# Attention 0 rebuilt around pairs of batches, attention 3 with its reciprocal by transfers, and hinted loops, in a four-layer decoder on one core

## The edit

Attention 0 takes over the two-pass form of attention 3, with two batches in the places of two heads: four pairs, unrolled, input in four transfers of two batches each, and no wait for the residual ahead of it (moe0's VectorE waits for that instead). The values are projected straight into the layout that the context product wants. The query mask is multiplied onto the reciprocal, and GpSimd scales the context with it. ScalarE copies out the outputs of one batch of a pair, VectorE those of the other. The sum of Wo's blocks stands on two groups of partitions, and VectorE forms it twice, after the maxima of the second pair.

In attention 3 the two rows of sums go by transfer into a 64 x 16 tile, the reciprocal is taken there, goes to DRAM and comes back by transfer to 32 partitions for each head. The transposes of the values and of the input stand later in the order of TensorE and ScalarE. All loops outside attention 0 are restricted to the engine that runs them and carry a hint on the jump back.

```diff
+
+def looped(e, first, end): return e.bass.Fori(first,end,engines=bass.OrderedEngineSet([e.engine]),hint_back_edge=True)
...
-def attn0(nc, K, C0T, C0N, x_nat, wqkv_d, wo_d, cond_row, condT_d):
+def attn0(nc, K, C0T, C0N, x_nat, wqk_d, wv_d, wo_d, cond_row, pc_d):
...
-            e.dma_start(wqkv[:],wqkv_d).then_inc(s_w,16)
-            e.dma_start(wor[:],wo_d).then_inc(s_w,16)
-            e.dma_start(vm[:],condT_d).then_inc(s_w,16)
-            e.dma_start(hm[32:48],cond_row.partition_broadcast(16)).then_inc(s_w,16)
-            e.dma_start(x[:],x_nat).then_inc(s_x,16)
+            for t,d in ((wqk[:],wqk_d),(wv[:],wv_d),(pc[:],pc_d)): e.dma_start(t,d).then_inc(s_w,16)
+            e.dma_start(x[:,0:4],x_nat[:,0:4]).then_inc(s_xp[0],16)
+            for hh in range(2): e.dma_start(cm[hh*64:hh*64+64],cond_row.rearrange('(n h) s -> h n s',h=2)[hh].partition_broadcast(64)).then_inc(s_cm,16)
+            for n in range(1,NP): e.dma_start(x[:,4*n:4*n+4],x_nat[:,4*n:4*n+4]).then_inc(s_xp[n],16)
+            for o in (0,64): e.dma_start(wor[o:o+16],wo_d).then_inc(s_wos,16)
+            for n in range(NP):
+                e.wait_ge(s_cs,n+1)
+                if n>=2: e.wait_ge(s_rv,n-1)
+                else: e.wait_ge(s_z,3)
+                e.dma_start(RS[0:32,n%2],CS[32:64,n%2]).then_inc(s_rs[n%2],16)
+                e.dma_start(RS[64:96,n%2],CS[96:128,n%2]).then_inc(s_rs[n%2],16)
+        def evicted(e,n):
+            if n>0:
+                for hh in range(2): e.wait_ge(s_oc[hh],n)
-            e.wait_ge(s_w,64); e.wait_ge(s_x,16); e.wait_ge(s_wos,1)
-            with e.Fori(0,8) as b:
-
-                e.wait_ge(s_hT, b)
-                for h in range(2):
-                    i=nc.tensor.matmul(psj[0:96,:],wqkv[:,h,:],x[:,b*2+h,:],start=h==0,stop=h==1)
-                i.then_inc(s_proj,1)
-                e.wait_ge(s_va, b+1)
...
+            def proj(n):
+                e.wait_ge(s_xp[n],16)
+                if n>=1: e.wait_ge(s_qk,2*n); e.wait_ge(s_mx,8*n)
+                evicted(e,4*(n-2))
+                for t in range(2):
+                    dst=(psP,psX[0])[t]
+                    for d in range(2):
+                        for hh in range(2):
+                            i=T.matmul(dst[hh*64:hh*64+64,:],wqk[:,d,t,:],x[:,(2*n+hh)*2+d,:],start=d==0,stop=d==1)
+                    i.then_inc(s_p,1)
+                if n>=1: e.wait_ge(s_v4,n)
+                    for hh in range(2):
+                        for d in range(2):
+                            u=kc*2+hh
+                            i=T.matmul(psV[:,u*16:u*16+16],x[:,(2*n+hh)*2+d,kc*128:(kc+1)*128],wv[:,d,:],start=d==0,stop=d==1)
+                i.then_inc(s_vt,1)
+            def scan(n,qc):
+                if qc==0: e.wait_ge(s_qk,n*2+2); evicted(e,4*(n-2))
+                for hh in range(2):
+                    o=hh*64; u=n*8+qc*2+hh
+                    if u>=2: e.wait_ge(s_mx,u-1)
+                    T.matmul(psX[hh][:,:],QA[o:o+34,n%2,qc*128:(qc+1)*128],KA[o:o+34,n%2,:],start=True,stop=True).then_inc(s_X,1)
+            def turn_max(n):
+                e.wait_ge(s_mx,n*8+8)
+                if n>=1: e.wait_ge(s_qm,n)
+                    i=T.transpose(psN[:,qc*128:(qc+1)*128],NM[:,qc,:],K.ident[:])
+                i.then_inc(s_nt,1)
+            def scores(n,kc):
+                if kc==0: e.wait_ge(s_qm,n+1); evicted(e,4*(n-1))
+                for hh in range(2):
+                    o=hh*64; u=n*8+kc*2+hh
+                    if u>=2: e.wait_ge(s_e,u-1)
+                    T.matmul(psE[hh][:,:],KA[o:o+34,n%2,kc*128:(kc+1)*128],QM[o:o+34,:],start=True,stop=True).then_inc(s_L,1)
+            def context(n,kc):
+                e.wait_ge(s_e,n*8+kc*2+2)
+                if kc==0:
+                    e.wait_ge(s_v4,n+1)
+                    if n>=1: e.wait_ge(s_cs,n)
+                for hh in range(2):
+                    i=T.matmul(psC[hh*64:hh*64+64,:],V4[:,n%2,kc,hh,:],PT[:,kc,hh,:],start=kc==0,stop=kc==3)
+                i.then_inc(s_c,1)
+            def outputs(n):
+                e.wait_ge(s_ct,n+1); e.wait_ge(s_e,8*min(n+2,NP)); e.wait_ge(s_mx,8*min(n+3,NP))
+                for step in range(4):
+                    bank=(psE,psX)[step%2]
+                    for hh in range(2):
+                        o=hh*64
+                        if step>=2: e.wait_ge(s_oc[hh],4*n+step-1)
+                        if step<2:
+                            for i in range(2):
+                                sc=step*2+i
+                                j=T.matmul(bank[hh][:,i*256:(i+1)*256],CT[o:o+16,n%2,sc*128:(sc+1)*128],wos[o:o+16,:],start=True,stop=True)
+                        else: j=T.matmul(bank[hh][:,:],wos[o:o+16,(step-2)*128:(step-1)*128],CT[o:o+16,n%2,:],start=True,stop=True)
+                        j.then_inc(s_o[hh],1)
+            e.wait_ge(s_w,48)
+            proj(0)
+            for qc in range(4): scan(0,qc)
+            for n in range(NP):
+                more=n+1<NP
+                if more: proj(n+1)
+                turn_max(n)
+                if n>=1: context(n-1,3)
+                scores(n,0)
+                if more: scan(n+1,0)
+                scores(n,1)
+                if more: scan(n+1,1)
+                context(n,0)
+                scores(n,2)
+                if more: scan(n+1,2)
+                context(n,1)
+                scores(n,3)
+                if more: scan(n+1,3)
+                context(n,2)
+                if n==0: e.wait_ge(s_z,5)
+                if n>=1: outputs(n-1)
+            context(NP-1,3)
+            outputs(NP-1)
+        def copy_out(e,op,n,hh,step):
+            e.wait_ge(s_o[hh],4*n+step+1)
+            b=2*n+hh; src=((psE,psX)[step%2])[hh]
+            if step<2: op(C0T[:,2*step:2*step+2,b*256:(b+1)*256],src[:,:].rearrange('p (h t) -> p h t',h=2)).then_inc(s_oc[hh],1)
+            else: op(C0N[:,b*2+step-2,:],src[:,:]).then_inc(s_oc[hh],1)
...
+            def evac_v(n):
+                e.wait_ge(s_vt,n+1)
+                if n>=2: e.wait_ge(s_c,(n-2)*4+4)
+                else: e.wait_ge(s_z,3)
+                A.activation(V4[:,n%2,:,:,0:16],psV[:,0:128].rearrange('p (k h v) -> p k h v',k=4,h=2),ACT.Copy).then_inc(s_v4,1)
+            def exps(n,kc):
+                for hh in range(2):
+                    e.wait_ge(s_L,n*8+kc*2+hh+1)
+                    if n>=1: e.wait_ge(s_c,(n-1)*4+kc+1)
+                    A.activation(PT[:,kc,hh,:],psE[hh][:,:],ACT.Exp).then_inc(s_e,1)
+            def evac_c(n):
+                e.wait_ge(s_c,n*4+4)
+                if n>=2: e.wait_ge(s_ct,n-1); e.wait_ge(s_rs[n%2],n//2*32)
+                A.activation(CS[:,n%2,:],psC[:,:],ACT.Copy).then_inc(s_cs,1)
+            act=lambda o,i: A.activation(o,i,ACT.Copy)
+            evac_v(0)
+            for n in range(NP):
+                more=n+1<NP
+                if n>=1: evac_c(n-1)
+                exps(n,0)
+                if more: evac_v(n+1)
+                for kc in range(1,4): exps(n,kc)
+                if n>=1:
+                    for step in range(4): copy_out(e,act,n-1,0,step)
+            evac_c(NP-1)
+            for step in range(4): copy_out(e,act,NP-1,0,step)
+        @b_.gpsimd
+        def _(e):
+            G.memset(V4[:],1.0).then_inc(s_z,1)
+            G.memset(RS[:],1.0).then_inc(s_z,1)
+            for n in range(NP):
+                e.wait_ge(s_rv,n+1)
+                if n>=2:
+                    for hh in range(2): e.wait_ge(s_o[hh],4*(n-1))
+                G.tensor_tensor(CT[:,n%2,:],CS[:,n%2,:],RV[:],ALU.mult).then_inc(s_ct,1)
...
+            V.memset(NM[:],0.0).then_inc(s_z,1)
+            e.wait_ge(s_w,48); e.wait_ge(s_z,3); e.wait_ge(s_cm,32)
+            def rows_q(n):
+                e.wait_ge(s_p,2*n+1)
+                V.tensor_scalar(QA[:,n%2,:],psP[:,:],pc[:,3:4],pc[:,2:3],ALU.add,ALU.mult).then_inc(s_qk,1)
+            def rows_k(n):
+                if n>=1: e.wait_ge(s_qk,n*2)
+                V.tensor_scalar(CB[:],cm[:,n,:],pc[:,0:1],pc[:,1:2],ALU.mult,ALU.add).then_inc(s_m,1)
+                e.wait_ge(s_m,n+1); e.wait_ge(s_p,2*n+2)
+                if n>=2: e.wait_ge(s_L,(n-2)*8+8)
+                V.scalar_tensor_tensor(KA[:,n%2,:],psX[0][:,:],pc[:,3:4],CB[:],ALU.add,ALU.mult).then_inc(s_qk,1)
+            def maximum(n,qc):
+                for hh in range(2):
+                    e.wait_ge(s_X,n*8+qc*2+hh+1)
+                    if n>=1 and qc==0: e.wait_ge(s_nt,n)
+                    V.tensor_reduce(NM[:,qc,hh*64+32:hh*64+33],psX[hh][:,:],AX.X,ALU.max,negate=True).then_inc(s_mx,1)
+            def rows_m(n):
+                e.wait_ge(s_nt,n+1); e.wait_ge(s_qk,n*2+2)
+                if n>=1: e.wait_ge(s_L,n*8)
+                V.tensor_tensor(QM[:],psN[:,:],QA[:,n%2,:],ALU.add).then_inc(s_qm,1)
+            def recip(n):
+                e.wait_ge(s_rs[n%2],n//2*32+32)
+                V.reciprocal(RS[:,n%2,:],RS[:,n%2,:]).then_inc(s_rc,1)
+                e.wait_ge(s_rc,n+1)
+                if n>=1: e.wait_ge(s_ct,n)
```

(105 more changed lines are left out.)

66 lines of the change are left out of this document (5 added, 61 removed).

## What the kernel has to compute

```python
xt = jnp.transpose(x, (0, 2, 1))                      # 8 x 512 x 256
q, k, v = xt @ Wq[1], xt @ Wk[1], xt @ Wv[1]          # 8 x 512 x 16
scores = jnp.einsum('bqd,bkd->bqk', q, k) / 4
scores = scores * hmask + (1.0 - hmask) * -1e+30      # hmask by key
attn = jax.nn.softmax(scores, axis=2) * vmask         # vmask by query
out = jnp.tile(attn @ v, (1, 1, 16)) @ Wo             # 8 x 512 x 256
```

```python
scores = jnp.einsum('bhqd,bhkd->bhqk', qh, qh) / jnp.sqrt(32)
logits = (scores * cmask + (1.0 - cmask) * -1e+30) * rmask
ctx = jax.nn.softmax(logits, axis=-1) @ qh
out = ctx.reshape(B, T, 256) @ Wo.T
```

## The kernel as it stood

| what | value |
| --- | --- |
| median of three runs | 6044.16 us |
| the profiled execution's own time | 6007.26 us |
| its span | 6005.7 us |
| TensorE busy, of the span | 5147.7 us (86%) |
| VectorE busy | 2923.6 us (49%) |
| ScalarE busy | 1759.1 us (29%) |
| GpSimd busy | 1980.3 us (33%) |
| granted TensorE clock, mean | 0.75 |

### One profiled run, no edit

The page is one execution under the profiler, slowest core; times in us unless marked ns, Lnnn a source line. Parts: engine busy times, 40 slices in busy tenths (PEclk is TensorE's granted clock), DMA queues, the critical chain, the costliest instruction groups (busy, mean ns, idle before and its releaser), DMA issues. The chain is left out here.

```text
span 6005.7 us, 174225 instructions
## 1 busy us (share of the span) xinstructions
PE 5147.7 (86%) x68720; PEld 3455.1 (58%) x68720; DVE 2923.6 (49%) x16663; ACT 1759.1 (29%) x7522; POOL 1980.3 (33%) x4435
## 2 busy tenths in 40 slices
PE   6799978799999999999975587888887887799988
PEld 2233654588898898899875444544444444233333
DVE  2211001378888888888876243243343343355521
ACT  2200112234444444444433122232232232233320
POOL 0010010034444444444444266566555566100000
PEclk7699998655555555555555699888998898799989
DMA  1030431000000000000000367677676777200000
GB/s 60 0 116 0 176 107 49 13 4 4 4 4 4 4 4 4 4 4 4 4 3 31 139 238 250 210 235 247 234 232 218 229 241 245 83 15 15 15 19 28
DMA packets 115693, 525.03 MB, mean 87 GB/s; under 512 B 21025, under 2 KB 33441, under 8 KB 110896
## 3 DMA queue, kind: packets, MB, share of 16 engines
q0 software_dynamic: 85632, 415.00, 20.8%
q1 hardware_dynamic: 26960, 95.00, 4.3%
q10 hardware_dynamic: 2304, 4.20, 0.2%
HBM read 485.06 MB, written 20.97 MB: 84 GB/s over the span
## 5 line engine op out<-in xcount | busy, mean ns | idle before, releaser
L858 POOL DMA_INDIRECT e_ring<-in_emb_dram,e_ix x680 | 692.7, 1019 | 488.6 <-PE e_o L902 253.7
L902 PE MATMUL e_o<-e_ring,e_dg 128*128 128x512 f32 x1360 | 662.4, 639 | 160.1 <-ACT e_dg L953 103.1
L529 PE MATMUL k_ps<-k_hl,k_wlo 128*128 128x8 f16 x16384 | 607.9, 169 | 149.8 <-ACT k_hl L605 149.4
L529 PEld LDWEIGHTS k_ps<-k_hl,k_wlo 128*128 128x128 f16 x16384 | 525.5, 105 | 234.4 <-ACT k_hl L605 167.4
L533 PE MATMUL k_ps<-k_hl,k_whi 128*128 128x16 f16 x16384 | 609.2, 175 | 19.7 <-DVE k_hl L742 7.1
L902 PEld LDWEIGHTS e_o<-e_ring,e_dg 128*128 128x128 f32 x1360 | 271.1, 205 | 519.6 <-issue 393.7
L533 PEld LDWEIGHTS k_ps<-k_hl,k_whi 128*128 128x128 f16 x16384 | 516.5, 105 | 75.0 <-DVE k_hl L742 10.9
L529 PE MATMUL g_ps<-g_hl,g_wlo 128*128 128x8 f16 x12288 | 436.7, 168 | 40.2 <-DVE g_hl L695 36.1
L533 PE MATMUL g_ps<-g_hl,g_whi 128*128 128x16 f16 x12288 | 441.5, 174 | 0.0
L858 POOL DMA_INDIRECT XT<-in_emb_dram,e_ix x344 | 350.9, 1020 | 274.3 <-issue 111.0
L953 ACT ACTIVATE e_dg<-ident,e_cf 128x128 f32<-128x128 f32 x1024 | 327.0, 390 | 343.8 <-remote 160.9
(11 more groups left out here) (298 smaller groups left out, 8820.6 us busy)
## 6 DMA issues: line engine op xcount, KB each, us to landing
m_w<-in_w_dram SPq DMA_DIRECT2D x8, 2816.0 KB, 9.8
e_ring<-in_emb_dram,e_ix POOLq DMA_INDIRECT x680
m_w<-in_w2a_dram SPq DMA_DIRECT2D x8, 1280.0 KB, 12.6
XT<-in_emb_dram,e_ix POOLq DMA_INDIRECT x344
XT<-in_xT_dram SPq DMA_DIRECT2D x1, 4096.0 KB, 12.2
a_x<-in_x_nat_dram SPq DMA_DIRECT2D x1, 4096.0 KB, 15.2
expert_rows<-m_zero SPq DMA_DIRECT2D x1, 4096.0 KB, 23.5
m_xr<-expert_rows POOLq DMA_DIRECT2D x8, 512.0 KB, 4.0
```

What stands on the lines that cost most here:

```text
L529: T.matmul(P[:,j,1,:],lo[:,kc,(m0+j)*128:(m0+j+1)*128],x[:,kc,0,:],start=(j==0 and kc==0),stop=False,skip_group_check=True)
L858: e.indirect_dma_start(ring[u%NR][k],None,emb_d,IND(ixs[:,i%2,g*4+k:g*4+k+1],0),bounds_check=4095,oob_is_err=False).then_inc(s_ga[u%NR],16)
L902: x=T.matmul(pso[i%2][:,:],dg[:,g%2,k,:],ring[u%NR][k][:,256:768],start=g==0 and k==0,stop=g==NGR-1 and k==3)
```

## A guess before measuring

TensorE was taken to bound both attentions; 6044 less 140 (attention 0), 8 (attention 3) and 8 (loop hints) gave 5888 us, between 5850 and 5945, with faster at 0.96.

## Timing with the edit

Run time went down by 2.7%.

The kernel after takes 5885.67 us (median of four runs, 5859.05 to 5900.48) against 6043.98 us before (median of four, 6036.95 to 6057.58): a ratio of 0.9731, with a 95% interval from 0.9692 to 0.977, or 158 us less. The profiled execution of after lasted 5887.32 us, close to its median; that of before lasted 6007.26 us, some 37 us under its own. So the two spans (6005.7 and 5885.7 us) differ by only 120 us, and it has to be seen where the difference lies.

What follows compares the result with a forecast made beforehand.

Steps and rivals of the forecast that it cites:

- 140 us on attention 0: Attention 0: two batches sharing TensorE end it near 156 us, 150 earlier, of which 140 us was taken as gain.
- 8 on attention 3: Attention 3: about 25 us from removing two waits, less 17 us lost to added transfers, 8 us net gain.
- 8 on hints on the loops: Loops: hints were taken to save 8 us.
- a price of 3.72 us: Four full-width products took 3.72 us in attention 0; four of two heads side by side took 1.02 us in attention 3.
- 28 us for the work of one pair: Attention 0: a pair of batches takes 28 us, against 69 us for two batches before; four pairs take 112 us.
- The early start: Attention 0: inputs no longer wait for the residual's load, so work starts near 18 us instead of 33.
- 5 us for the weight sum: Attention 0: the weight sum, two of 7 us on VectorE in mid-stage, costs about 5 us.
- 10 us for a clock that stays low for a while: Attention 0: gain cut from 150 to 140 us, as the clock may stay under attention 3's 0.98 for a while.
- the count of products: Attention 0, per pair: 48 scan, score and context products 12 us, projection 4, values about 6, outputs 5, rest 1.
- the two waits: Attention 3: value transposes wait 0.89 us in 32 pairs, the 3.34 us reciprocal delays maxima; removing both gives about 25 us.
- The 17 us: Attention 3: two more transfers delay every fourth pair's output projection by about 2 us, the end by 3: 17 us lost.
- The feared side: Late transfers hold VectorE 5 us per pair, 160 us, and clock 0.6 eats 50: about 6100 us; slower given 0.02.

## Afterwards

### Why the prediction was right, and where its terms were not

The forecast of 5888 us was met (5885.67 us), but by luck: errors that cancelled. It had put 140 us on attention 0, 8 on attention 3 and 8 on hints on the loops; the stages gave 112, 45 and 0.

**The mechanism in attention 0 was right.** The main cause of the measured gain is that two batches go through TensorE side by side, in a form that doesn't wait for VectorE to scale the exponentials; attention 0 ends at 198.7 us instead of 310.4. TensorE is busy 62 us less there (149.4 us instead of 211.5), idle 36 us less, and starts 14 us earlier. The 64 product records of the scores filled 58.7 us before, and those of the scan fill 31.0 us now, with much the same length for one record (1038 and 968 ns), so they overlap. The Trainium skill's page TensorE: Matmul & The Clock Gate, in Part 3: Packing small matmuls, says that small products at different tile positions of the array run at the same time; the trace agrees. Of the idle time, 41.2 us had been waits for the scaling. With the new attention 0 alone, all else old, the kernel took 5871.71 us against 5976.23 us beside it, and the stage had the same 198.7 us. That run holds the edit as a whole: the pairing and the two-pass form weren't run apart. The forecast had compared a price of 3.72 us for four full-width records with one of 1.02 us for four side by side; but the first has the length of half clock: in the projection of attention 3 four such records take 1.98 us at full clock and 3.55 us at half. So pairing halves the price and doesn't cut it to a quarter. Its sum used the 1.02 us alone, and its 28 us for the work of one pair came out: a loop from projection to projection took 27.9 us (86.02 to 113.90 us). The early start came as forecast, at 19 us against 18.

**Its length was mis-sized by 28 us.** The sum had 5 us for the weight sum and allowed 10 us for a clock that stays low for a while. (Its terms give an end at 154 us, not the 156 that it names, which changes little.) The two 7 us reductions on VectorE made TensorE wait 13.4 us. With that sum moved to the idle GpSimd the stage ended at 171.0 us, 27.7 us earlier: the wait, and as much again from the clock, which then stood at full until about 127 us. In the change as it stands the clock is at half from 52 to 72 us and again from 123 us to the end, and the loop body takes 20 us there instead of 12.5 (124.46 to 144.76 us, against 96.50 to 109.02 us). So two terms failed, the weight sum by 8 us and the allowance for the clock by the rest, some 20 us; the count of products didn't.

**Attention 3 gained 45 us, not 8, and the short reciprocal wasn't needed for it.** The forecast saw the two waits (0.89 us of the transposes for ScalarE, and the maxima behind the 3.34 us reciprocal) and sized them at 25 us together, less than the 28 us that the first alone makes in 32 pairs. With the new order of transposes and copies alone, and the old reciprocal, the stage went from 648.0 to 600.1 us. Three pairs in four took 15.3 us instead of 16.7, the fourth 16.5 instead of 16.9: about 35 us of waits. The other 13 us were clock: five pairs of before had a stretch at half clock and took 1.65 us more than their like, and the end of the stage ran largely at half clock (0.64 in the last pair). The order removes both waits, since the transposes now also fill the time in which the fourth scan had waited for the maxima. The transfers add nothing to that: with them a pair takes the same 15.3 us, and the stage 603.0 us. The 17 us that the forecast had set against the gain, for a longer way from the sums to the output, came to 2 us: the waits of the output projection for the context are 10.3 us in 3 places after, of which 8.6 is the end of the stage, where 8.3 us had stood before. Their chain has time enough inside a pair.

**The feared side did exist, by another way.** The prediction's strongest way to a slower kernel was that the transfers hold up VectorE by 5 us in each pair. With the transfers alone, in the old order, attention 3 took 740.5 us, 92 more than before, 2.9 us a pair. But VectorE wasn't held up: pairs in which the clock held took 15.67 us, less than the 16.70 of before. In the others TensorE's clock fell behind the 0.89 us wait, to 0.78 on average in mid-stage, and they took about 25.5 us. With the same transfers and ScalarE's copy moved ahead, so that the wait was gone, the clock was 1.00 and the stage 575.6 us, shorter than with the change's own order (591.7 to 603.0). The new order in the change takes that wait away too; in its three executions no pair was slowed by more than 1.1 us before the stage's end.

**The hints on loops gave nothing.** The 8 us had no row behind them. moe0, which has most of the loops, took 621.3 us before and 621.1 after, lora3 195.8 and 196.1, and with plain loops again moe0 took 620.9.

### What to carry to other kernels

When a kernel has stages one after the other, compare the two traces stage by stage, from first product to first product: totals can agree for the wrong reasons, and a stage that no one touched can differ by 75 us between executions (1772.5 to 1848.1 here). Before pricing a new form from two rows of a trace, see that both ran at the same clock (3.72 us at half was 1.98 at full). A short wait on a busy TensorE can cost more than its length when the clock falls behind it (0.89 us of wait, and pairs of 25.5 us instead of 15.67), so put independent work into it, as the new order did; look at the granted clock of the stretch beside the busy share, which stays near full either way. Before making a long instruction shorter, see whether moving other work into its shadow isn't enough: a pair took 15.29 us with the 3.34 us reciprocal and with the 0.23 us one.

### What the hardware showed unexpectedly

The old order of attention 3, with the same 0.89 us wait in nearly every pair, ran at a granted clock of 0.98 in mid-stage with the long reciprocal (648.0 us in all) and at 0.78 with the short one and its transfers (740.5 us). The long one didn't rule the fall out: in another execution of that attention 3, with only attention 0 changed, one pair fell to half clock behind the same wait and took 25.49 us, and the clock of that stretch was 0.90 (655.5 us in all). The products' durations show two levels, half and full: four records of 34 rows took 1.92 us or 1.02 us. The Trainium skill's page TensorE: Matmul & The Clock Gate, under A second HAM failure mode: psum-queue depth-cycling, says of another kernel that frequent short idles between groups of products made the clock go down and up between its two levels, and that throughput was lost by it; the run at 0.78 agrees, with its pairs of 15.67 and 25.5 us, and the one at 0.98 has the same idles and hardly any of the loss. Why some pairs fell and others not wasn't settled.

In attention 0 TensorE ran at half clock through a stretch in which it was busy all the time (21.00 us of 21, clock 0.52) with scans, scores and contexts; it ran the same work at full clock in 95 to 109 us (1.00). The clock had risen before that during the projections and value products (0.80 in 86 to 95 us). That is an observation of these stretches: with twelve full-height products added between the contexts, the clock rose in one loop (0.76 instead of 0.50 in 52 to 72 us) and was at half in a later one that had run at full without them, and the stage took 183.6 us instead of 171.0. So no rule is shown.
